# Decoder block on eight cores: softmax sums spread by one matmul with a fixed 0/1 matrix, and inverted by ScalarE as exp(-ln(sum))

## The chip, the cores and the metric

The kernel runs on all 8 cores of one Trainium2 chip. Each core has a TensorE (PE) for matmuls, a VectorE (DVE), a ScalarE (ACT), a GpSimd (POOL) and a SyncE (SP) that starts DMAs. A batch of 4 sequences is cut so that two cores share one sequence: each core returns 256 of its 512 tokens. The cores don't talk to each other. The metric is device time in microseconds (us) of the slowest core, as the median of several executions.

## The reference

```python
x = x + mamba(layernorm(x))                      # 512 tokens, width 128, inner 256, state 16
x = x + xattn(layernorm(x), ctx, ctx)            # below
x = x + moe(layernorm(x))                        # 8 experts, top 1, 128 -> 512 -> 128, ReLU

def mha(xq, xk, xv, ..., causal):                # H = 16 heads of width HD = 8
    q, k, v = project(xq), project(xk), project(xv)
    scores = q @ k.T / sqrt(8)                   # masked if causal
    w = softmax(scores, axis=-1)
    out = w @ v                                  # per head, 8 columns
    return concat_heads(out) @ Wo + bo

def xattn(x, encoder_k, encoder_v):
    h = mha(x, x, x, ..., causal=True)           # self attention, keys: 512 tokens
    return mha(h, encoder_k, encoder_v, ..., causal=False)   # cross attention, keys: 154 tokens
```

The part that the change touches is the division in `softmax`: the kernel multiplies unnormalised `exp(scores - max)` with `v`, and divides by the sum of the exponentials afterwards.

## The kernel before, in words

Everything is one straight program for each engine, written out by loops in Python; the engines meet only at semaphores (class `Signal`: `.by(instruction, step)` counts a step as done, `wait_ge(sig.sem, sig.at(step))` waits for it). No scheduler reorders anything. The stages follow one another: layernorm and Mamba (to about 104 us), self attention (to about 155 us), cross attention (to about 184 us), the experts (to the end).

In both attentions the 16 heads go in G = 4 groups of GH = 4. The queries (NQ = 256) lie along the free axis. Head c of a group has 32 partitions: the product of the probabilities with `v1a` (or `v2a`, `v2b`) puts its 8 values in partitions 32c to 32c+7, and since column HD = 8 of these matrices is one, its sum of exponentials in partition 32c+8. The argument `a` is 0 in self attention and 1 in cross attention. Before the change a group g is normalised like this:

1. DVE `take_pv` (L958) copies the product (128x256, f32) from PSUM to `ot`, which is the tensor `spa`.
2. PE `turn_sums` (L1357): two matmuls with 128 tokens of `ot` each as weights and the matrix `sum_of` (128x4, a one where row = 32c+8) as moving operand: the sums come out with tokens on partitions, 8 columns.
3. DVE `invert_sums` (L962): reciprocal of these 128x8 numbers into `rsum`, which is the tensor `u`.
4. PE `spread_sums` (L1365): eight matmuls, one for each head and half of the tokens, with one column of `rsum` broadcast to 32 as weights and the identity as moving operand. That turns each reciprocal back and spreads it over the 32 partitions of its head, in PSUM.
5. DVE `normalise` (L966): `ot` times that PSUM tile, into `on`, which is the tensor `uT`.
6. PE `project_h` (L1373) or `project_o2` (L1477) multiplies `on` with the output weights, adding up over g.

In self attention these steps are laid over the loop `for k in range(H + SUM_LAG)`, which PE, ACT and DVE all run: step k holds the maximum of head k, the scores of head k-7 (PE `scores`, L1334 and L1336; ACT `exponentials`, L711), a quarter of the product of a group (PE `times_v`, L1348), and from k = SUM_LAG = 15 on, for group g = (k-15)//4, step 2 at remainder 0, step 4 at remainder 1, step 6 at remainder 2. `scores` of a head waits for the exponentials of the head two before it; `times_v` of a group's first quarter waits for the exponentials of the group's last head. ACT's `nm_copy` (L704) hands SP a tile with the negated maxima, which SP sends into `q_stack` (L409); the scores of heads 12 to 15 wait for the last of these. In cross attention the groups come one after another at the end: PE `cross_scores`, ACT's exponentials (L735), PE `cross_times_v` (L1464, L1466), steps 1 to 6. `keep_busy(n, bank)` (L1054) issues n matmuls of zeros whose result nobody reads. All multi-pass f32 matmuls show as two records each in the trace, so L1365's eight matmuls show as x16.

Of the kernel before, what the change touches and what calls it, by code (L numbers as in the profile page):

```python
# [7 lines left out]
ALU = mybir.AluOpType  # L8
ACT = mybir.ActivationFunctionType
# [19 lines left out]
GH = 4  # L29
# [59 lines left out]
def decoder_kernel(nc, x, ctx_tokens, w_in_d, cw_row, w_xp_d, w_bc_d, w_dt_d, cols_d, rows_d, mats_d, w1_d, w2_d, b2_d, out):  # L89
    ctx = ExitStack()  # L90
    with ctx:
# [35 lines left out]
        select = sb("select", [PARTS * 2 * N, 2 * N], BF16)  # L127
        sum_of = sb("sum_of", [P, GH])
        diag_dp = sb("diag_dp", [P, DT, P])
# [191 lines left out]
        sum_ps = sig("sum_ps", [(a, g) for a in range(2) for g in range(G)])  # L321
        spread_ps = sig("spread_ps", [(a, g) for a in range(2) for g in range(G)])
        normed = sig("normed", [(a, g, s) for a in range(2) for g in range(G) for s in ("recip", "on")])
        h_ps = sig("h_ps", ["h"])
# [95 lines left out]
        def _(pool):  # L420
# [19 lines left out]
            for e in range(E):  # L440
                last = pool.memset(prefer[:, e:e + 1], float(E - e))
            one(last, "prefer")

            one(pool.memset(sum_of[:, :], 0.0), "sum0")
            one(pool.affine_select(out=sum_of[:, :], in_=sum_of[:, :], compare_op=ALU.not_equal, fill=1.0,
                                   base=-HD, pattern=[[-32, GH]], channel_multiplier=1), "sum")
            one(pool.memset(v1a[:, :, :, :], 0.0), "v1")
# [91 lines left out]
        def _(act):  # L539
# [162 lines left out]
            def nm_copy(g):  # L702
                act.wait_ge(nm_ps.sem, nm_ps.at(g))
                nm_sb.by(nc.scalar.copy(nmT[:, g, :], ps[0:PARTS * GH, 2, 0:NQ]), g)  # L704

            def exponentials(h):
                act.wait_ge(sc_ps.sem, sc_ps.at(h))
                if h >= PT_RING:
                    act.wait_ge(pv_ps.sem, pv_ps.at((0, (h - PT_RING) // GH)))
                at = (3 + 2 * (h % 2)) * BANK  # L710
                probs.by(nc.scalar.activation(pth[:, h % PT_RING, :], psf[:, at:at + CAUSAL], ACT.Exp, scale=SCALE), h)  # L711

            for k in range(H + EXP_LAG):
                if 2 <= k + 2 < H // 2:
                    to_stack("q", k + 2)
                    to_stack("k1", k + 2)
                if k % GH == 0 and 0 < k // GH <= G:
                    nm_copy(k // GH - 1)
                if 0 <= k - EXP_LAG < H:
                    exponentials(k - EXP_LAG)  # L720
            act.wait_ge(h_ps.sem, h_ps.at("h"))
            h_sb.by(nc.scalar.activation(hT[:, :], ps[:, 2, 0:NQ], ACT.Identity, bias=col("bo1")), "h")
# [7 lines left out]
            for g in range(G):  # L730
                act.wait_ge(csc_ps.sem, csc_ps.at(g))
                if g >= 2:
                    act.wait_ge(pv_ps.sem, pv_ps.at((1, g - 2)))
                at = (3 if g % 2 == 0 else 0) * BANK
                cprobs.by(nc.scalar.activation(ptc[:, g % 2, :], psf[:, at:at + CROSS], ACT.Exp, scale=SCALE), g)  # L735

            act.wait_ge(f_stat.sem, f_stat.at("ag1"))
# [23 lines left out]
        def _(dve):  # L761
# [191 lines left out]
            def take_pv(a, g):  # L953
                dve.wait_ge(pv_ps.sem, pv_ps.at((a, g)))
                if a and g >= 2:

                    dve.wait_ge(normed.sem, normed.at((a, g - 2, "on")))
                pv_sb.by(nc.vector.tensor_copy(ot[:, g % 2, :], ps[:, pv_bank(a, g), 0:NQ]), (a, g))  # L958

            def invert_sums(a, g):  # L960
                dve.wait_ge(sum_ps.sem, sum_ps.at((a, g)))
                normed.by(nc.vector.reciprocal(rsum[:, g % 2, 0:CT * GH], ps[:, pv_bank(a, g), NQ:NQ + CT * GH]), (a, g, "recip"))  # L962

            def normalise(a, g):
                dve.wait_ge(spread_ps.sem, spread_ps.at((a, g)))
                normed.by(nc.vector.tensor_tensor(on[:, g, :], ot[:, g % 2, :], ps[:, pv_bank(a, g), NQ:2 * NQ], ALU.mult), (a, g, "on"))  # L966

            for k in range(H + SUM_LAG):
                if k < H:
                    reduce_self(k)  # L970
                    if k % GH == GH - 1:
                        g = k // GH
                        max_parts(nm_split, g, s_max, s_max.at((k, CT - 1)), negm[:, g, :, :], nmr[:, g, :, :], lambda j, g=g: nmp[:, g, :, j, :])
                if 0 <= k - PV_LAG < H and (k - PV_LAG) % GH == GH - 1:
                    take_pv(0, (k - PV_LAG) // GH)
                if k >= SUM_LAG:
                    g, step = divmod(k - SUM_LAG, GH)
                    if step == 0:
                        invert_sums(0, g)
                    if step == 1:  # L980
                        normalise(0, g)
# [14 lines left out]
            for g in range(G):  # L996
                if g == 0:
                    take_pv(1, 0)
                invert_sums(1, g)
                if g + 1 < G:  # L1000
# [44 lines left out]
        def _(pe):  # L1045
# [293 lines left out]
            def times_v(g, j):  # L1339
                if j == 0:  # L1340
                    pe.wait_ge(probs.sem, probs.at(GH * g + GH - 1))
                    if g >= 2:
                        pe.wait_ge(normed.sem, normed.at((0, g - 2, "on")))
                    elif g == 1:
# [7 lines left out]

            def turn_sums(a, g):

                pe.wait_ge(pv_sb.sem, pv_sb.at((a, g)))
                for i in range(CT):
                    last = mm(ps[:, pv_bank(a, g), NQ + i * GH:NQ + (i + 1) * GH], ot[:, g % 2, tile(i)], sum_of[:, :], start=True, stop=True)  # L1357
                sum_ps.by(last, (a, g))

            def spread_sums(a, g):  # L1360

                pe.wait_ge(normed.sem, normed.at((a, g, "recip")))
                for i in range(CT):
                    for c in range(GH):
                        last = mm(ps[32 * c:32 * c + 32, pv_bank(a, g), NQ + i * P:NQ + (i + 1) * P],  # L1365
                                  rsum[:, g % 2, i * GH + c:i * GH + c + 1].to_broadcast([P, 32]), ident[:, :], start=True, stop=True)
                spread_ps.by(last, (a, g))

            def project_h(g):
                if g == 0:  # L1370
                    pe.wait_ge(nm_sb.sem, nm_sb.at(G - 1))
                pe.wait_ge(normed.sem, normed.at((0, g, "on")))
                last = mm(ps[:, 2, 0:NQ], wo[0][:, g, :], on[:, g, :], start=(g == 0), stop=(g == G - 1))  # L1373
# [11 lines left out]
            for k in range(H + SUM_LAG):  # L1385
# [15 lines left out]
                if k >= SUM_LAG:  # L1401
                    g, step = divmod(k - SUM_LAG, GH)
                    if step == 0:
                        turn_sums(0, g)
                    if step == 1:
                        spread_sums(0, g)
# [51 lines left out]
            def cross_times_v(g):  # L1458
                pe.wait_ge(cprobs.sem, cprobs.at(g))
                pe.wait_ge(nm2_sb.sem, nm2_sb.at(1))  # L1460
                if g < 2:
                    pe.wait_ge(normed.sem, normed.at((0, G - 1, "on")))
                for c in range(GH):
# [8 lines left out]
            def project_o2(g):  # L1472
                if g == 0:
                    pe.wait_ge(cprobs.sem, cprobs.at(G - 2))
                pe.wait_ge(normed.sem, normed.at((1, g, "on")))
                for t in range(CT):
# [7 lines left out]
            for g in range(G):  # L1484
                turn_sums(1, g)
                if g + 1 < G:
                    cross_times_v(g + 1)
                if g == G - 1:
                    project_o2(g - 2)
                spread_sums(1, g)  # L1490
                if g and g != G - 2:
# [112 lines left out]
```

## Time and profile before

| what | value |
|---|---|
| median of 3 runs | 221.72 us (221.03 to 222.66) |
| the profiled execution's own time | 222.22 us |
| its span, first to last instruction, slowest core (core 0) | 220.5 us |
| spans of the 8 cores | 216.6 to 220.5 us |
| PE busy | 196.7 us, 89% of the span |
| DVE, ACT, POOL busy | 134.1, 105.9, 54.8 us |

The profiled execution lasted 222.22 us, of which 1.7 us lie around the span. Times in the rows are counted from the start of the span of core 0.

### The profile page before, as it was taken

What the parts mean: (1) busy time and instruction counts of PE and PEld (TensorE: products, weight loads), DVE (VectorE), ACT (ScalarE), POOL (GpSimd) and SP (SyncE); (2) the same over time, 40 slices, a digit from 0 to 9 for tenths busy, and PEclk for the clock granted to TensorE, in tenths of its full rate; (3) what the DMA queues carried; (4) which work ended last, traced back from release to release, by engine and by line L of the source; (5) the groups of instructions that cost most, each with busy time, mean ns of one, the idle gap of its engine ahead of it and who ended that gap; (6) DMA issues with size and microseconds to landing.
All of it is one profiled execution on the core that took longest, in us unless ns stands there. A gap on an engine that the chain in (4) does not pass through costs nothing.

```text
span 220.5 us, 3707 instructions; the slowest of 8 cores (216.6 to 220.5 us)
## 1 busy us (share of the span) xinstructions
PE 196.7 (89%) x1395; PEld 132.8 (60%) x1402; DVE 134.1 (61%) x238; ACT 105.9 (48%) x230; POOL 54.8 (25%) x91
## 2 busy tenths in 40 slices
PE   7299998599989998696899899989899999999994
PEld 2186657367567876333566455654444575899994
DVE  2592598989999799955577986113386244312122
ACT  3313859939736834100488565640352601445350
POOL 6993081167782776420000000000000000000000
PEclk9769999889999999959999999999999999999999
DMA  6846980000000010052300000000000000000000
GB/s 99 226 161 183 309 268 9 1 0 0 0 0 3 21 43 3 3 57 38 33 4 3 1 4 0 4 0 3 0 3 3 1 3 0 3 0 3 0 0 24
DMA packets 5545, 8.37 MB, mean 38 GB/s; under 512 B 2247, under 2 KB 4889, under 8 KB 5145
## 3 DMA queue, kind: packets, MB, share of 16 engines
q1 hardware_dynamic: 5529, 8.15, 15.1%
q8 instruction: 11, 0.18, 0.3%
q14 instruction: 5, 0.04, 0.1%
HBM read 6.88 MB, written 0.13 MB: 32 GB/s over the span
## 4 chain that ended last, share of the span: by engine, by line
PE 64%; DVE 25%; issue 4%; DMA 4%; ACT 1%; SPq 1%; DVEq 0%; ACTq 0%
DVE hs L818 10%; PE ps L1517 7%; PE ps L1510 6%; PE ps L1134 6%; PE ps L1054 5%; PE ps L1069 4%; DVE wy L835 4%; DMA w_in<-in_w_in 4%; PE ps L1164 3%; PE ps L1348 3%; DVE negm L940 3%; PE ps L1279 3%; PE ps L1334 2%; PE ps L1305 2%; PE ps L1357 2%
## 5 line engine op out<-in xcount | busy, mean ns | idle before, releaser
L818 DVE TENSOR_TENSOR_SCAN hs<-dA,ps 128x1024 f32<-128x1024 f32 x16 | 36.4, 2279 | 3.5 <-PE ps L1134 3.5
L1134 PE MATMUL ps<-diag,uT 128*128 128x256 f32 x128 | 36.1, 409 | 1.2 <-issue 1.0
L598 ACT ACTIVATE dA<-dts,a_neg 128x255 f32<-128x255 f32 x64 | 27.0, 496 | 2.6 <-DVE hs L818 2.6
L1134 PEld LDWEIGHTS ps<-diag,uT 128*128 128x128 f32 x128 | 22.9, 199 | 5.3 <-issue 2.6
L487 POOL TENSOR_TENSOR ysum<-ysum,wy 128x512 f32<-128x512 f32 x16 | 20.3, 1272 | 10.5 <-DVE wy L835 9.9
L1054 PE MATMUL ps<-busy 128*128 128x512 bf16 x75 | 21.1, 405 | 1.7 <-DVE dA L765 1.2
L940 DVE TENSOR_REDUCE negm<-ps 128x1 f32<-128x384 f32 (+1 forms) x32 | 18.6, 618 | 4.1 <-PE ps L1306 3.9
L747 ACT ACTIVATE wy<-ps,cols 128x256 f32<-128x256 f32 x32 | 13.1, 469 | 13.0 <-PE ps L1517 11.3
L711 ACT ACTIVATE hs<-ps 128x896 f32<-128x896 f32 x16 | 14.7, 917 | 9.3 <-PE ps L1336 9.2
L835 DVE TENSOR_TENSOR wy<-hs,ps 128x1024 f32<-128x1024 f32 x16 | 19.1, 1197 | 0.0
L1517 PEld LDWEIGHTS ps<-w,wy 128*128 128x128 f32 x128 | 16.3, 192 | 0.8 <-issue 0.2
L1040 DVE SCALAR_TENSOR_TENSOR w_conv<-ps,wte,w_conv 128x128 f32<-128x128 f32 x16 | 4.9, 346 | 19.2 <-PE ps L1517 19.2
L1517 PE MATMUL ps<-w,wy 128*128 128x128 f32 x128 | 16.5, 276 | 0.0
L1510 PE MATMUL ps<-w_conv,w 128*128 128x256 f32 x64 | 16.1, 382 | 0.0
L469 POOL TENSOR_TENSOR diag<-ident,bt 128x256 f32<-128x256 f32 x16 | 10.2, 644 | 20.3 <-DVE wy L835 9.7
L1164 PE MATMUL ps<-wy,ident 128*128 128x512 f32 x22 | 13.0, 685 | 1.7 <-DVE wy L835 1.7
L1054 PEld LDWEIGHTS ps<-busy 128*128 128x128 bf16 x82 | 8.0, 104 | 9.0 <-issue 2.6
L1510 PEld LDWEIGHTS ps<-w_conv,w 128*128 128x128 f32 x64 | 11.2, 191 | 1.1
L1151 PE MATMUL ps<-bcs,select 96*128 96x256 bf16 x32 | 6.2, 276 | 6.0 <-DVE wy L835 6.0
L614 ACT ACTIVATE diag<-ident,bt 128x128 f32<-128x128 f32 x32 | 10.9, 391 | 0.1
L1069 PE MATMUL ps<-xnT,w_conv 128*128 128x256 f32 x32 | 9.1, 451 | 1.9 <-DVE w_conv L886 1.9
L1305 PE MATMUL ps<-k_stack,q_stack 89*128 89x384 bf16 (+1 forms) x32 | 10.3, 357 | 0.4 <-DVE negm L940 0.2
(227 smaller groups left out, 321.8 us busy)
## 6 DMA issues: line engine op xcount, KB each, us to landing
w<-in_w SPq DMA_DIRECT2D x2, 2048.0 KB
mats<-in_mats SPq DMA_DIRECT2D x1, 1028.0 KB, 8.8
k_stack<-parts_k SPq DMA_DIRECT2D x11, 64.0 KB
hs<-in_cw SPq DMA_DIRECT2D x1, 512.0 KB, 6.5
k_stack<-parts_k SPq DMA_DIRECT2D x9, 38.5 KB
x_tok<-in_x SPq DMA_DIRECT2D x2, 128.0 KB, 3.7
w_in<-in_w_in SPq DMA_DIRECT2D x1, 256.0 KB, 7.8
rows<-in_rows SPq DMA_DIRECT2D x1, 196.0 KB, 8.7
```

Source lines behind the costliest of these rows:

```text
L487: pool_summed.by(pool.tensor_tensor(ysum[:, :, :], so_far, new, ALU.add), (c, p, n))
L598: last = nc.scalar.activation(dA[:, order.index((c, p)) % DA_RING, d, n, 1:CH], dts[:, c, d, 1:CH], ACT.Exp, scale=a_neg[:, d, 2 * p + n:2 ...
L818: last = nc.vector.tensor_tensor_scan(hs[:, p, :, :, :].rearrange("p d n t -> p (d n t)"), dA[:, k % DA_RING, :, :, :].rearrange("p d n t ...
L835: weighed.by(nc.vector.tensor_tensor(wy[:, k % W_RING, :, :, :].rearrange("p d n t -> p d (n t)"), hs[:, p, :, :, :].rearrange("p d n t -> ...
L940: s_max.by(nc.vector.tensor_reduce(negm[:, h // GH, i, h % GH:h % GH + 1], ps[:, n % MAX_RING, 0:CH + P * (i + 1)].unsqueeze(1), AX.X, ALU ...
L1054: mm(ps[:, bank, :], busy[:, 0:P], busy[:, :], start=True, stop=True)
L1069: last = mm(ps[:, c, chunk(d)], w_conv[:, k, tile(d)], xnT[:, c * CH + k:c * CH + k + CH], start=(k == 0), stop=(k == CONV - 1))
L1134: last = mm(bank[:, :, tile(t)], uT[:, c, t, tile(d)], diag[:, k % DIAG_RING, 2 * t:2 * t + 2, :].rearrange("p n t -> p (n t)"), start=Tru ...
L1164: last = mm(two(ps[:, 5, :]), ident[:, :], wy[:, order.index((c, p)) % W_RING, :, n, :], start=(p == 0 and n == 0), stop=(p == PAIRS - 1 a ...
L1305: mm(ps[:, n % MAX_RING, 0:w], q_stack[0:KMAX, h, tile(i)], k_stack[0:KMAX, h, 0:w], start=True, stop=False)
L1510: up_ps.by(mm(ps[:, n // 2 % 4, chunk(n % 2)], w1[:, e, tile(f)], fxnT[:, :], start=True, stop=True), (e, f))
L1517: last = mm(ps[:, 4 + e % 2, tile(t)], h1[:, (e * FC + f) % H1_RING, tile(t)], w2[:, e, f, :], start=(f == 0), stop=(f == FC - 1))
```

## The change

The matrix `sum_of` becomes 128x128: column 32c+m is one at row 32c+8, for all 32 values of m. With it as weights one matmul (128x256, f32) of `ot` gives the sums already spread over each head's 32 partitions, tokens still along the free axis, so nothing is turned. ACT then reads these 128x256 sums from PSUM, writes their natural logarithm to `rsum`, and in a second instruction that waits for the first (signal `inverse`) replaces it with exp(-1 x log). DVE multiplies `ot` with `rsum` in SBUF. PE's `turn_sums`, its eight matmuls and DVE's reciprocal are gone. The matmul stands where `turn_sums` stood; ACT's pair stands at the same step k, after that step's exponentials, and in cross attention after the exponentials of group g+2 (the last two at the end).

```diff
-        sum_of = sb("sum_of", [P, GH])
+        sum_of = sb("sum_of", [P, GH, 32])
...
-            one(pool.memset(sum_of[:, :], 0.0), "sum0")
-            one(pool.affine_select(out=sum_of[:, :], in_=sum_of[:, :], compare_op=ALU.not_equal, fill=1.0,
-                                   base=-HD, pattern=[[-32, GH]], channel_multiplier=1), "sum")
+            one(pool.memset(sum_of[:, :, :], 0.0), "sum0")
+            one(pool.affine_select(out=sum_of[:, :, :], in_=sum_of[:, :, :], compare_op=ALU.not_equal, fill=1.0,
+                                   base=-HD, pattern=[[-32, GH], [0, 32]], channel_multiplier=1), "sum")
...
+            def invert_sums(a, g):
+                act.wait_ge(sum_ps.sem, sum_ps.at((a, g)))
+                if g >= 2:
+                    act.wait_ge(normed.sem, normed.at((a, g - 2)))
+                elif a:
+                    act.wait_ge(normed.sem, normed.at((0, G - 1)))
+                inverse.by(nc.scalar.activation(rsum[:, g % 2, :], ps[:, pv_bank(a, g), NQ:2 * NQ], ACT.Ln), (a, g, "ln"))
+                act.wait_ge(inverse.sem, inverse.at((a, g, "ln")))
+                inverse.by(nc.scalar.activation(rsum[:, g % 2, :], rsum[:, g % 2, :], ACT.Exp, scale=-1.0), (a, g, "exp"))
...
-            for k in range(H + EXP_LAG):
+            for k in range(H + SUM_LAG):
...
                     exponentials(k - EXP_LAG)
+                if k >= SUM_LAG and (k - SUM_LAG) % GH == 0:
+                    invert_sums(0, (k - SUM_LAG) // GH)
...
                 cprobs.by(nc.scalar.activation(ptc[:, g % 2, :], psf[:, at:at + CROSS], ACT.Exp, scale=SCALE), g)
+                if g >= 2:
+                    invert_sums(1, g - 2)
+            invert_sums(1, 2)
+            invert_sums(1, 3)
...
-            def invert_sums(a, g):
-                dve.wait_ge(sum_ps.sem, sum_ps.at((a, g)))
-                normed.by(nc.vector.reciprocal(rsum[:, g % 2, 0:CT * GH], ps[:, pv_bank(a, g), NQ:NQ + CT * GH]), (a, g, "recip"))
-
             def normalise(a, g):
-                dve.wait_ge(spread_ps.sem, spread_ps.at((a, g)))
-                normed.by(nc.vector.tensor_tensor(on[:, g, :], ot[:, g % 2, :], ps[:, pv_bank(a, g), NQ:2 * NQ], ALU.mult), (a, g, "on"))
+                dve.wait_ge(inverse.sem, inverse.at((a, g, "exp")))
+                normed.by(nc.vector.tensor_tensor(on[:, g, :], ot[:, g % 2, :], rsum[:, g % 2, :], ALU.mult), (a, g))
...
-            def turn_sums(a, g):
+            def spread_sums(a, g):
 
                 pe.wait_ge(pv_sb.sem, pv_sb.at((a, g)))
-                for i in range(CT):
-                    last = mm(ps[:, pv_bank(a, g), NQ + i * GH:NQ + (i + 1) * GH], ot[:, g % 2, tile(i)], sum_of[:, :], start=True, stop=True)
-                sum_ps.by(last, (a, g))
-
-            def spread_sums(a, g):
-
-                pe.wait_ge(normed.sem, normed.at((a, g, "recip")))
-                for i in range(CT):
-                    for c in range(GH):
-                        last = mm(ps[32 * c:32 * c + 32, pv_bank(a, g), NQ + i * P:NQ + (i + 1) * P],
-                                  rsum[:, g % 2, i * GH + c:i * GH + c + 1].to_broadcast([P, 32]), ident[:, :], start=True, stop=True)
-                spread_ps.by(last, (a, g))
+                sum_ps.by(mm(ps[:, pv_bank(a, g), NQ:2 * NQ], sum_of[:, :, :].rearrange("p c m -> p (c m)"), ot[:, g % 2, :], start=True, stop=True), (a, g))
```

How it moves instructions on PE in self attention, group g = 1 (`hs` is the tensor of the probabilities, `spa` is `ot`, `u` is `rsum`). Before:

```order
L1348 MATMUL ps<-hs,v1a 32x256 x3
L1357 MATMUL ps<-sum_of,spa 128x4 [waits pv_sb]
L1357 MATMUL ps<-sum_of,spa 128x4
L1334 MATMUL ps<-q_stack,k_stack 128x256 [waits probs]
L1334 MATMUL ps<-q_stack,k_stack 128x256 x2
L1336 MATMUL ps<-mask_k,identb 128x128
L1334 MATMUL ps<-q_stack,k_stack 128x128
L1336 MATMUL ps<-mask_k,identb 128x128
L1348 MATMUL ps<-hs,v1a 32x256 x4
L1365 MATMUL ps<-ident,u 32x128 [waits normed]
L1365 MATMUL ps<-ident,u 32x128 x7
L1334 MATMUL ps<-q_stack,k_stack 128x256 [waits probs]
```

The same place on PE after the change, where line numbers are those of the new file (L1343 and L1345 are the scores, L1357 is `times_v`, L1365 is the one matmul):

```order
L1357 MATMUL ps<-hs,v1a 32x256 x3
L1365 MATMUL ps<-spa,sum_of 128x256 [waits pv_sb]
L1343 MATMUL ps<-q_stack,k_stack 128x256 [waits probs]
L1343 MATMUL ps<-q_stack,k_stack 128x256 x2
L1345 MATMUL ps<-mask_k,identb 128x128
L1343 MATMUL ps<-q_stack,k_stack 128x128
L1345 MATMUL ps<-mask_k,identb 128x128
L1357 MATMUL ps<-hs,v1a 32x256 x4
L1343 MATMUL ps<-q_stack,k_stack 128x256 [waits probs]
```

Two turning matmuls have become one of 256 columns in the same place, and the eight between `times_v` and the next scores are gone.

The second place is ACT in self attention: L721 are the exponentials of one head each, L704 is `nm_copy`, L712 and L714 the new pair. The piece of the difference for groups 0 and 1:

```order
+L721 ACTIVATE hs<-ps 128x896 [waits pv_ps,sc_ps]
+L712 ACTIVATE u<-ps 128x256 [waits sum_ps]
+L714 ACTIVATE u<-u 128x256 [waits inverse]
 L704 CAST w_in<-ps 12x256 [waits nm_ps]
-L711 ACTIVATE hs<-ps 128x896 [waits pv_ps,sc_ps] x7
-L722 ACTIVATE dts<-ps,cols 128x256 [waits h_ps]
+L721 ACTIVATE hs<-ps 128x896 [waits pv_ps,sc_ps] x4
+L712 ACTIVATE u<-ps 128x256 [waits sum_ps]
+L714 ACTIVATE u<-u 128x256 [waits inverse]
```

Each pair stands between two heads' exponentials, the first one ahead of the last `nm_copy` as well. The third place is PE in cross attention, groups 1 and 2. Before:

```order
L1464 MATMUL ps<-hs,v2a 32x256 x3
L1466 MATMUL ps<-hs,v2b 32x256 x4
L1365 MATMUL ps<-ident,u 32x128 [waits normed]
L1365 MATMUL ps<-ident,u 32x128 x7
L1477 MATMUL ps<-mats,uT 128x128 [waits normed,cprobs]
L1477 MATMUL ps<-mats,uT 128x128
L1357 MATMUL ps<-sum_of,spa 128x4 [waits pv_sb]
L1357 MATMUL ps<-sum_of,spa 128x4
```

The same place after the change (L1460 and L1462 are `cross_times_v`, L1473 is `project_o2`):

```order
L1460 MATMUL ps<-hs,v2a 32x256 x3
L1462 MATMUL ps<-hs,v2b 32x256 x4
L1473 MATMUL ps<-mats,uT 128x128 [waits normed,cprobs]
L1473 MATMUL ps<-mats,uT 128x128
L1365 MATMUL ps<-spa,sum_of 128x256 [waits pv_sb]
```

The projection of group 0 now follows the product of group 2 directly.

## Rows read from the trace of the kernel before

**Rows 1.** The page, parts 1 and 2: busy us by engine; granted clock in tenths, 40 slices.
```profile
PE 196.7 (89%) x1395; PEld 132.8 (60%) x1402; DVE 134.1 (61%) x238; ACT 105.9 (48%) x230; POOL 54.8 (25%) x91
...
PEclk9769999889999999959999999999999999999999
```

**Rows 2.** Chain of waits in self attention: start, us, what was last.
```profile
138.09 0.44 PE ps L1365 x16
...
141.19 0.43 PE ps L1334 x3
...
142.48 0.54 PE ps L1357 x4
...
144.11 0.44 PE ps L1365 x16
...
145.72 0.63 PE ps L1373 x2
...
146.89 0.93 ACT hs L711
...
148.50 0.54 PE ps L1357 x4
...
149.60 0.48 PE ps L1365 x16
...
150.11 0.43 DVE uT L966
```

**Rows 3.** Timeline, last group of self attention: start, us, instruction, idle time before.
```profile
151.71 0.43 DVE L958 COPY spa<-ps 128x256 f32<-128x256 f32 x1 [1.18 <-PE ps L1348]
...
153.89 0.42 DVE L966 TENSOR_TENSOR uT<-spa,ps 128x256 f32<-128x256 f32 x1 [0.85 <-PE ps L1365]
154.36 0.30 PEld L1373 LDWEIGHTS ps<-uT,mats 128*128 128x128 f32 x2 [0.50 <-DVE uT L966]
...
155.10 0.47 ACT L722 ACTIVATE dts<-ps,cols 128x256 f32<-128x256 f32 x1 [7.30 <-PE ps L1373]
```

**Rows 4.** Timeline, cross attention, groups 1 to 3.
```profile
177.57 0.42 DVE L958 COPY spa<-ps 128x256 f32<-128x256 f32 x1 [0.82 <-PE ps L1466]
177.87 0.52 PEld L1477 LDWEIGHTS ps<-mats,uT 128*128 128x128 f32 x4 [0.20 <-issue]
...
178.31 0.53 PEld L1357 LDWEIGHTS ps<-sum_of,spa 128*128 128x128 f32 x4
...
179.99 0.42 DVE L958 COPY spa<-ps 128x256 f32<-128x256 f32 x1 [0.82 <-PE ps L1466]
...
182.27 0.42 DVE L966 TENSOR_TENSOR uT<-spa,ps 128x256 f32<-128x256 f32 x1 [0.95 <-PE ps L1365]
```

**Rows 5.** ACT's instructions by form: busy us, mean ns; idle time before.
```profile
L642 ACT ACT_TABLE_LOAD x1 | 1.3, 1283 | 0.0
L583 ACT ACTIVATE spa<-spa 128x512 f32<-128x512 f32 x2 | 1.3, 630 | 0.1
```

**Rows 6.** Timeline, ACT's logarithm and exponential of the last layernorm.
```profile
184.82 0.30 ACT L545 ACTIVATE frs<-fmv,eps 128x2 f32<-128x2 f32 x1 [8.10 <-DVE fmv L774]
185.14 0.20 ACT L547 ACTIVATE frs<-frs 128x2 f32<-128x2 f32 x1
```

**Rows 7.** Timeline, negated maxima on SP, their first use, exponentials of head 13.
```profile
119.53 18.50 SPq L409 DMA_DIRECT2D q_stack<-w_in  x4
...
122.16 0.27 PEld L1334 LDWEIGHTS ps<-q_stack,k_stack 92*128 92x128 bf16 x3
...
137.33 0.70 SPq L409 DMA_DIRECT2D q_stack<-w_in  x1
...
143.57 0.92 ACT L711 ACTIVATE hs<-ps 128x896 f32<-128x896 f32 x1 [0.82 <-PE ps L1336]
```

**Rows 8.** Stretches: us, PE, PEld, DVE, ACT, POOL busy; then PEclk, DMA share, GB/s.
```profile
92.00:94.00 2.00, 0.41 (x4) 0.12 (x2) 2.00 (x2) 0.26 (x1) 1.40 (x2) 0.81 0.11 30
...
158.00:160.00 2.00, 1.28 (x18) 0.73 (x19) 1.08 (x2) 1.07 (x2) 0.00 (x0) 1.00 0.00 0
```

More of the change, by code:

```diff
@@ L321, in decoder_kernel @@
         sum_ps = sig("sum_ps", [(a, g) for a in range(2) for g in range(G)])
-        spread_ps = sig("spread_ps", [(a, g) for a in range(2) for g in range(G)])
-        normed = sig("normed", [(a, g, s) for a in range(2) for g in range(G) for s in ("recip", "on")])
+        inverse = sig("inverse", [(a, g, s) for a in range(2) for g in range(G) for s in ("ln", "exp")])
+        normed = sig("normed", [(a, g) for a in range(2) for g in range(G)])
         h_ps = sig("h_ps", ["h"])
@@ L955, in take_pv @@
                 if a and g >= 2:
-                    dve.wait_ge(normed.sem, normed.at((a, g - 2, "on")))
+                    dve.wait_ge(normed.sem, normed.at((a, g - 2)))
                 pv_sb.by(nc.vector.tensor_copy(ot[:, g % 2, :], ps[:, pv_bank(a, g), 0:NQ]), (a, g))
-            def invert_sums(a, g):
-                dve.wait_ge(sum_ps.sem, sum_ps.at((a, g)))
-                normed.by(nc.vector.reciprocal(rsum[:, g % 2, 0:CT * GH], ps[:, pv_bank(a, g), NQ:NQ + CT * GH]), (a, g, "recip"))
             def normalise(a, g):
-                dve.wait_ge(spread_ps.sem, spread_ps.at((a, g)))
-                normed.by(nc.vector.tensor_tensor(on[:, g, :], ot[:, g % 2, :], ps[:, pv_bank(a, g), NQ:2 * NQ], ALU.mult), (a, g, "on"))
+                dve.wait_ge(inverse.sem, inverse.at((a, g, "exp")))
+                normed.by(nc.vector.tensor_tensor(on[:, g, :], ot[:, g % 2, :], rsum[:, g % 2, :], ALU.mult), (a, g))
             for k in range(H + SUM_LAG):
@@ L977, in _ @@
                     g, step = divmod(k - SUM_LAG, GH)
-                    if step == 0:
-                        invert_sums(0, g)
                     if step == 1:
@@ L998, in _ @@
                     take_pv(1, 0)
-                invert_sums(1, g)
                 if g + 1 < G:
@@ L1342, in times_v @@
                     if g >= 2:
-                        pe.wait_ge(normed.sem, normed.at((0, g - 2, "on")))
+                        pe.wait_ge(normed.sem, normed.at((0, g - 2)))
                     elif g == 1:
@@ L1371, in project_h @@
                     pe.wait_ge(nm_sb.sem, nm_sb.at(G - 1))
-                pe.wait_ge(normed.sem, normed.at((0, g, "on")))
+                pe.wait_ge(normed.sem, normed.at((0, g)))
                 last = mm(ps[:, 2, 0:NQ], wo[0][:, g, :], on[:, g, :], start=(g == 0), stop=(g == G - 1))
@@ L1403, in _ @@
                     if step == 0:
-                        turn_sums(0, g)
-                    if step == 1:
                         spread_sums(0, g)
@@ L1461, in cross_times_v @@
                 if g < 2:
-                    pe.wait_ge(normed.sem, normed.at((0, G - 1, "on")))
+                    pe.wait_ge(normed.sem, normed.at((0, G - 1)))
                 for c in range(GH):
@@ L1474, in project_o2 @@
                     pe.wait_ge(cprobs.sem, cprobs.at(G - 2))
-                pe.wait_ge(normed.sem, normed.at((1, g, "on")))
+                pe.wait_ge(normed.sem, normed.at((1, g)))
                 for t in range(CT):
@@ L1484, in _ @@
             for g in range(G):
-                turn_sums(1, g)
+                spread_sums(1, g)
                 if g + 1 < G:
@@ L1489, in _ @@
                     project_o2(g - 2)
-                spread_sums(1, g)
                 if g and g != G - 2:
```

## The prediction

> **What bounds the kernel now.** The page's first part says that PE is busy for 89% of the span and ACT for 48% [rows 1]. An average over stages decides nothing, so I read the chain of waits next, in the two stretches that the change touches. From 138 to 148 us, the middle of self attention, the chain is PE all the way: the eight spreading matmuls stand on it twice, 0.44 us each, the turning matmuls once with 0.54, and ACT only once, at the end, with head 15's exponentials [rows 2]. So in groups 0 and 1 PE's instructions bound, one after the other. From 148.5 us on that changes: after the turning of group 2 the chain soon goes through the spread to DVE's multiplication and from there to the projection [rows 2], and group 3 is a ladder in which DVE's copy, PE, DVE and PE wait for each other [rows 3]. There only the latency of the ladder counts. In cross attention both kinds occur: PE is late once, in group 2, and the last group is a ladder again [rows 4]. Everything ahead of 135 us, and the experts after 184 us, hold nothing of the change but the building of `sum_of`.
>
> **The spreading matmuls in groups 0 and 1 of self attention.** They vanish, and nothing takes their place between `times_v` and the next scores. Two times 0.44 us of chain [rows 2]: -0.88. This holds as long as ACT, which gets the work, does not become late itself. What ACT gets: a logarithm and an exponential of 128x256, f32. The trace has this form at 128x512, with 0.630 us [rows 5], and at 128x2, with 0.20 us [rows 6], which makes 0.20 + 254 x (0.43/510) = 0.41 us for 256 columns; the upper bound is the 0.47 of a 128x256 activation that reads PSUM and takes a bias column [rows 3], the lower one 0.35. Between a logarithm and the exponential waiting for it lie 0.02 us (184.82 + 0.30 to 185.14) [rows 6]. With 0.05 to the waiting DVE (as from DVE's end at 154.31 to PE at 154.36 [rows 3]) the pair is 0.41 + 0.02 + 0.41 + 0.05 = 0.89 us, with ends 0.77 and 1.01.
>
> The gap of 0.02 is worth a look at the Trainium skill: "ScalarE: Activation LUTs", section "What ACT_TABLE_LOAD costs", says that consecutive activations overlap by about 93 ns. The row with the semaphore between the two shows a gap and no overlap; by the page each pair would be about 0.11 us shorter, and since three pairs stand on the path (below), an estimate by it ends 0.3 us below mine.
>
> Who queues behind the pair on ACT? In group 1, the exponentials of head 13. The one matmul starts where turning did, at 142.48, less 0.44 for group 0: 142.04. Its result reaches ACT 0.74 after its start (154.36 to 155.10, a matmul of the same form that waits for DVE [rows 3]), so the pair runs from 142.78 to about 143.65. Head 13 would have been ready at 143.57 - 0.44 = 143.13 [rows 7], so it is 0.5 late and ends at 144.6. The one that waits for it is the scores of head 15, which start some 0.6 ahead of the exponentials at 146.89 [rows 2], less 0.88: 145.4. It hides with 0.8 us to spare. In group 0 the pair also stands ahead of the last `nm_copy`, whose tile SP sent at 137.33 [rows 7] and which the scores of head 12 need at 141.19 [rows 2], now 140.75. Delayed by 0.5 it leaves at 137.85 with 2.9 us in hand; the first such tile was sent at 119.53 and used at 122.16, after 2.6 us [rows 7], so this is hidden too, but by little.
>
> **One matmul for two.** On PE it takes the place of the turning, 0.54 us in the chain [rows 2]. The nearest row is the projection in self attention, one f32 matmul of 128x256 with fixed weights that waits for DVE: 0.63 on the chain, of which some 0.1 is its own start [rows 2]. I take 0.54, so zero, with -0.1 and +0.1 as ends, on about five of the eight places.
>
> **The ladders.** Before, from the end of DVE's copy to the multiplication: group 3 of self attention 152.14 to 153.89, 1.75 us [rows 3]; last group of cross attention 180.41 to 182.27, 1.86 us [rows 4]. After: from DVE's end to ACT by way of one f32 matmul of 256 columns 0.79 us (154.31 to 155.10 [rows 3]), and the pair 0.89: 1.68. That is -0.07 and -0.18. Group 2 of self attention has the turning at 148.50 and the multiplication at 150.11 [rows 2], 1.61 from start to start; after, 0.74 + 0.89 = 1.63: 0. Together -0.25. A short reciprocal, the eight matmuls and two hand-overs go, two activations of 32 times the reciprocal's width come, and they nearly cancel. With the pair's two ends (0.12 us either way) on three ladders this is -0.6 to +0.1. The multiplication itself reads SBUF now and PSUM before; I take 0.42 us for both.
>
> **Group 2 of cross attention.** In groups 0 to 2 the spreading runs beside DVE's next copy, and its removal alone gives nothing there. Only in group 1 does it push something: the projection of group 0 starts at 177.87, and the turning of group 2 behind it at 178.31, while DVE's copy was done at 177.99 [rows 4]. Now the projection follows `cross_times_v` 0.44 earlier, and the one matmul can start at 178.04, bound by the copy: -0.27. Its ends are 0 and -0.44. ACT's exponentials of group 3 now stand behind the pair of group 0 and come at most 0.89 us later; PE wants them only after this matmul, so the whole step of group 2 covers them.
>
> **What costs nothing.** DVE's eight reciprocals between two ladders, since DVE idles there. On POOL two of the instructions that build constants at the start are wider (128x128 rather than 128x4); POOL's idle time between these and its first diagonal covers that, and without it the few tenths of a microsecond would come on top.
>
> **Sum.** -0.88 + 0 - 0.25 - 0.27 = -1.4 us. The profiled execution took 222.22 us (span 220.5 and 1.7 around it); it would take 220.8. The median of the runs is 221.72, 0.5 less, so I predict 220.3, or -0.6%. The bounds of the terms add up to -2.4 and -0.2 (219.3 to 221.5). About 1% (2.2 us) is what a measurement of this kernel tells from no change.
>
> **Rival 1: the matmuls count everywhere.** If all eight spreads are worth their 0.44 us, because what I take for cover (DVE's copy in cross attention, ACT in the ladders) moves up as well, the gain is 3.5 us: 218.2. For it: PE is busy nearly without a gap there. Against: in the ladders PE waits for DVE for 0.50 us [rows 3], and these waits don't shrink with its work.
>
> **Rival 2: ACT takes the place.** If the pair is late by more than the 0.8 us of slack, exponentials come late in groups 0 and 1 and return the 0.88 there, while the ladders stay as they are: 221.72 - 0.5 = 221.2. It decides when a pair costs 1.7 us rather than 0.9, or when the tile for `q_stack` lands later than 2.9 us after its start.
>
> **Rival 3, on the slower side: PE's clock falls.** PE has fewer instructions to fill its waits in the two endings. The granted clock fell to 0.81 in a stretch of 2 us in which PE was busy for 0.41 [rows 8], and one of the 40 slices, 5.5 us, stands at 5 tenths, the 1.2 GHz level [rows 1]. Such a slice at 156 or 184 us costs half of it, 2.8 us: 220.3 + 2.8 = 223.1. Against it: PE was busy for only 1.28 of 2 us at 158 us, with the clock at 1.00, its 2.4 GHz level [rows 8], and the endings keep `keep_busy`, so that I expect PE busy for 1.3 us or more in any 2 us. [...]
>
> **Rival 4: table loads.** If each logarithm and each exponential needed its own table, there would be 16 loads of 1.28 us [rows 5], 20.5 us, nearly all on the path: about 241. The softplus takes its exponential and logarithm with 0.1 us idle in all ahead of them [rows 5], and the new kernel is built with three loads, as before. The Trainium skill says as much ("ScalarE: Activation LUTs", section "Table sets: the hidden batching unit": one named set holds both functions), and the trace agrees.
>
> **How the numbers follow.** Forecast 0.58, rival 1 0.15, rival 2 0.17, rival 3 0.08, rival 4 0.02. The range goes from rival 1 to between rivals 2 and 3 with the runs' scatter: 218.3 to 222.6. Faster by over 1% means below 219.5: rival 1 and the lowest part of the forecast, 0.23. Slower by over 1% means above 223.9: rival 4, rival 3 if it comes twice, and what I don't see, 0.06. The rest, 0.71, is within 1%.
>
> **What would show it.** In the new profile: PE's records with 128x32 f32 weights from `u` gone; the time from head 8's scores to head 15's shorter by 0.9; in the last group of each attention 1.6 to 1.8 us from DVE's copy to its multiplication, with two activations of about 0.41 in it; the wait for the copy ahead of the matmul in group 2 of cross attention; clock at 1.00 from 105 us on. I am wrong if the activations take more than 0.5 or don't start 0.02 after each other, or if PE waits for ACT between heads 9 and 14.

## The result and the profile after

The new kernel takes 221.12 us (median of 12 runs, 220.30 to 222.16) against 221.92 us for the kernel before on the same chip (12 runs, 221.03 to 222.66): a ratio of 0.9963 with a 95% interval of 0.9946 to 0.998, so 0.8 us less, with 0.4 and 1.2 as ends. A second series gave 0.9953 (0.993 to 0.9976). The profiled execution took 221.12 us, with 219.3 of span on its slowest core. The page, parts 1 and 2, of the kernel after:

```profile
PE 193.8 (88%) x1258; PEld 127.9 (58%) x1258; DVE 133.1 (61%) x230; ACT 111.9 (51%) x246; POOL 55.0 (25%) x91
...
PEclk9769999889999999958999999999999999999999
```

PE lost 2.9 us of busy time and ACT gained 6.0 [rows 1]; the time moved by far less than either. The slow slice of the clock is where it was, in the Mamba stage, and none came at 156 or 184 us. The chain of waits in self attention:

```profile
138.03 0.43 PE ps L1343 x3
...
141.99 0.63 PE ps L1365 x2
...
146.04 0.93 ACT hs L721
...
147.65 0.64 PE ps L1365 x2
...
148.31 0.39 ACT u L712
148.70 0.02 issue
148.73 0.42 ACT u L714
...
149.18 0.44 DVE uT L978
```

The two entries of 0.44 us of the spreading matmuls [rows 2] are gone. The one matmul stands at 141.99 with 0.63, where turning had 0.54. The ladder of group 2 is now read off entry by entry: PE 0.64, logarithm 0.39, exponential 0.42, multiplication. ACT has no other entry ahead of 148 us than head 15's exponentials, as before. The timeline of the last group of self attention (start, us, instruction, idle time before it):

```profile
150.78 0.42 DVE L974 COPY spa<-ps 128x256 f32<-128x256 f32 x1 [1.18 <-PE ps L1357]
...
151.26 0.70 PE L1365 MATMUL ps<-spa,sum_of 128*128 128x256 f32 x2
...
151.99 0.38 ACT L712 ACTIVATE u<-ps 128x256 f32<-128x256 f32 x1 [2.85 <-PE ps L1365]
152.41 0.42 ACT L714 ACTIVATE u<-u 128x256 f32<-128x256 f32 x1
152.86 0.42 DVE L978 TENSOR_TENSOR uT<-spa,u 128x256 f32<-128x256 f32 x1 [1.65 <-ACT u L714]
```

From the copy's end (151.20) to the multiplication 1.66 us, against 1.75 [rows 3]. In cross attention DVE's rows show the rhythm of the groups. Two starts of before that [rows 4] don't have, and then all four of after:

```profile
172.34 0.42 DVE L958 COPY spa<-ps 128x256 f32<-128x256 f32 x1 [3.54 <-PE ps L1466]
175.42 0.42 DVE L958 COPY spa<-ps 128x256 f32<-128x256 f32 x1 [0.82 <-PE ps L1466]
```

```profile
171.32 0.42 DVE L974 COPY spa<-ps 128x256 f32<-128x256 f32 x1 [3.54 <-PE ps L1462]
174.48 0.42 DVE L974 COPY spa<-ps 128x256 f32<-128x256 f32 x1 [2.74 <-PE ps L1462]
...
176.73 0.42 DVE L974 COPY spa<-ps 128x256 f32<-128x256 f32 x1 [1.49 <-PE ps L1462]
...
178.98 0.42 DVE L974 COPY spa<-ps 128x256 f32<-128x256 f32 x1 [1.49 <-PE ps L1462]
...
181.05 0.42 DVE L978 TENSOR_TENSOR uT<-spa,u 128x256 f32<-128x256 f32 x1 [1.32 <-ACT u L714]
```

Copy to copy: before 3.08, 2.15 and 2.42 us, after 3.16, 2.25 and 2.25. The third step, where I had forecast -0.27, won 0.17, and the other two lost 0.18 together: nothing is left. Only the last ladder gained, 1.86 [rows 4] to 1.65. The chain of waits shows what fills the steps of 2.25 us:

```profile
174.48 0.44 DVE spa L974
...
174.96 0.70 PE ps L1365 x2
175.66 0.57 PE ps L1460 x8
176.23 0.43 PE ps L1462 x8
176.66 0.64 PE ps L1473 x4
177.30 0.60 PE ps L1365 x2
```

The copy, the one matmul and the two parts of the product with `v2a` and `v2b` make up a step. In group 2 the copy (done at 177.15) and the projection of group 0 end within 0.1 us of each other: the timeline has the matmul at 177.21, 0.06 behind the copy, and the chain, which names one of the two, puts it down to the projection.

**How small differences can be read.** The slowest core's span scatters by 1 us and more, but not in this part. From PE's first maximum-score matmul of self attention to five later events, the median of the 8 cores is (us; single cores lie within about 0.04 of it):

| kernel | projection, group 3 | first cross scores | last multiplication | first expert matmul | PE's end |
|---|---|---|---|---|---|
| before | 44.06 | 58.63 | 71.98 | 77.33 | 107.30 |
| after | 43.08 | 57.64 | 70.80 | 76.16 | 106.13 |
| after_again | 43.10 | 57.66 | 70.82 | 76.19 | 106.15 |

That first matmul itself starts anywhere between 106.4 and 110.3 us on the cores of before and after. So the change is worth 1.17 us, and 0.98 of it is there by the last projection of self attention. I compare the experiments by "PE's end", beside the device time.

### The profile page after: what moved, and what is told of

Read it like the earlier page. It is cut to its first block, busy times and chain, and to the rows that moved or that the text cites. A ratio compares the mean times of both kernels' runs of the same rounds, so it can differ in the third digit from the quotient of the medians.

```text
span 219.3 us, 3440 instructions; the slowest of 8 cores (215.5 to 219.3 us)
## 1 busy us (share of the span) xinstructions
PE 193.8 (88%) x1258; PEld 127.9 (58%) x1258; DVE 133.1 (61%) x230; ACT 111.9 (51%) x246; POOL 55.0 (25%) x91
## 4 chain that ended last, share of the span: by engine, by line
PE 62%; DVE 25%; issue 4%; DMA 3%; ACT 2%; SPq 1%; DVEq 0%; ACTq 0%
DVE hs L834 10%; PE ps L1512 7%; PE ps L1505 6%; PE ps L1143 6%; PE ps L1063 5%; PE ps L1078 4%; DVE wy L851 4%; DMA w_in<-in_w_in 3%; PE ps L1173 3%; DVE negm L956 3%; PE ps L1288 3%; PE ps L1357 3%; PE ps L1343 2%; PE ps L1314 2%; PE ps L1365 2%
## 5 line engine op out<-in xcount | busy, mean ns | idle before, releaser
L1063 PE MATMUL ps<-busy 128*128 128x512 bf16 x82 | 22.6, 402 | 1.2 <-DVE dA L781 1.2
L721 ACT ACTIVATE hs<-ps 128x896 f32<-128x896 f32 x16 | 14.6, 915 | 7.1 <-PE ps L1345 7.0
L974 DVE COPY spa<-ps 128x256 f32<-128x256 f32 x8 | 3.4, 425 | 15.8 <-PE ps L1462 9.3
```

The lines of the kernel that those rows point to most:

```text
L1063: mm(ps[:, bank, :], busy[:, 0:P], busy[:, :], start=True, stop=True)
```

## The experiments

Each edit is to the kernel after, ratios are to the kernel before on the same chip, and "trace" is PE's end against that of after (106.13).

**self_only**: the change in self attention alone; cross attention is turned, inverted by DVE and spread as before.

```diff
-                spread_sums(1, g)
+                turn_cross(g)
...
+                spread_cross(g)
```

> The new scheme in self attention only; cross attention inverts and spreads as before. Theory A (the gain is PE's in groups 0 and 1 of self attention, then a little on each ladder; in cross attention the dearer matmul and the shorter last ladder nearly cancel): by the traces 0.96 us of the 1.16 come before cross attention, so 0.95 us faster than the kernel before, 0.2 slower than the full change, and in its trace 180.4-like times from DVE's last copy of cross attention to its multiplication of 1.86 us again. Theory B (each removed spread is worth its 0.44 us wherever it stands): half of the gain is lost here, so it is 0.6 faster than before. Theory C (the gain in the traces is scatter between cores): no steady difference to the kernel before at either place.

Trace: 106.33, 0.97 below before, so self attention holds 0.97 of the 1.17. The device time doesn't show it: 221.94 us, ratio 1.0 (0.998 to 1.0019). The slowest core's span is 219.3 us on average, 0.9 below before's, but the time around it, 1.73 to 1.92 us in the other kernels, is 2.0 to 3.6 here. **self_only_again** repeats the same kernel on another occasion.

> The kernel with the new scheme in self attention only, again. It had a span 0.9 us shorter than the kernel before, but 2.7 us rather than 1.8 around the span. If that is a property of the kernel, it shows again (2.0 to 3.6 around the span, ratio 1.00); if it was that chip or job, the time around the span is 1.8 and the ratio 0.996.

Trace 106.34; device 221.63 us, 0.9978 (0.9954 to 1.0002), with 1.7 to 3.3 us around the span. So the longer time around the span shows again, as something of this kernel, and the ratio lies between the two expected. What this time is, I can't say; it stays open. The trace within the span is the same both times.

**eight_self**: after, with eight matmuls of the spreading's form put back where PE had it in groups 0 and 1, fed by `ident`, so that they wait for nothing; their result is never read.

```diff
+                    if step == 1 and g < 2:
+                        eight(1)
```

> The changed kernel, with eight f32 matmuls of the old spread's shape (identity columns as weights, result never read) put back at the old place in groups 0 and 1 of self attention. Theory A: PE bounds there, so each set costs its 0.44 us: 0.88 slower than the full change, about 0.3 faster than the kernel before; head 15's exponentials start 0.88 later. Rival (ACT's pair bounds these groups already): the matmuls hide behind the pair, under 0.3 us for both.

Device 221.81 us, 1.0 (0.9982 to 1.0019). Trace 107.02, +0.89; head 15's exponentials start 36.67 us after the first maximum-score matmul, against 35.78 after and 36.59 before. Its chain of waits has the two matmul groups back, and the rest as after:

```profile
138.65 0.44 PE ps L1370 x16
...
144.75 0.44 PE ps L1370 x16
...
147.53 0.93 ACT hs L721
```

The device can't tell this kernel from the one before any more; the trace leaves 0.28 of the 1.17. So the 0.88 is PE time, and not something else in the new order.

**eight_cross**: the same matmuls in groups 0 and 2 of cross attention, behind `cross_times_v` of the next group.

```diff
+                if g in (0, 2):
+                    pe.wait_ge(cprobs.sem, cprobs.at(G - 1 if g else G - 2))
+                    eight(2 if g else 5)
```

> The changed kernel, with such a set of eight matmuls put back at the old place in groups 0 and 2 of cross attention, beside DVE's copy of the next group (PE waits there for 0.55 us in the changed kernel). Theory A: they take 0.44 us of a wait of 0.55, so 0 to 0.1 us in all. Theory B (they count everywhere): 0.9 us slower than the full change.

Device 221.0 us, 0.9951 (0.9936 to 0.9966). Trace 106.15, +0.02. The timeline shows why:

```profile
173.90 0.62 PE L1370 MATMUL ps<-ident 128*32 128x128 f32 x16
174.15 0.42 DVE L974 COPY spa<-ps 128x256 f32<-128x256 f32 x1 [2.74 <-PE ps L1468]
...
174.63 0.70 PE L1365 MATMUL ps<-spa,sum_of 128*128 128x256 f32 x2
```

The eight are over while DVE still copies, and the one matmul starts 0.06 after the copy, with them or without (174.90 to 174.96 after). The same eight matmuls cost 0.44 each time in one place and 0.01 in the other: rival 1 falls. (Groups 1 and 3 of cross attention were not tried this way.)

**pair_cover**: a second exponential and logarithm, into a scratch tile, inside ACT's pair in groups 0 and 1 of self attention, where the pair is meant to be covered.

```diff
+                if a == 0 and g < 2:
+                    more.by(nc.scalar.activation(scratch[:, :], rsum[:, g % 2, :], ACT.Exp, scale=-1.0), (a, g, 0))
+                    act.wait_ge(more.sem, more.at((a, g, 0)))
+                    more.by(nc.scalar.activation(scratch[:, :], scratch[:, :], ACT.Ln), (a, g, 1))
+                    act.wait_ge(more.sem, more.at((a, g, 1)))
```

> The changed kernel, with a second exponential and logarithm (to a scratch tile) put between the pair's two in groups 0 and 1 of self attention, 0.84 us more for ACT in each. The result is the same. Theory A: ACT has about 0.8 us to spare in both, so 0.1 us in all; in group 0 nm_copy and the tile that SP sends come 0.84 later, and the scores of head 12 may wait up to 0.4 us for it: 0 to 0.5 us slower than the full change. Rival (what ACT does between two heads' exponentials comes out at the end): 1.7 us slower.

Device 221.0 us, 0.994 (0.9918 to 0.9962). Trace 106.25, +0.12 for two extra pairs. Even a pair of 1.7 us is nearly hidden. Where the 0.12 arises, its timeline shows:

```profile
139.21 0.70 SPq L411 DMA_DIRECT2D q_stack<-w_in  x1
...
141.27 0.22 PEld L1350 LDWEIGHTS ps<-q_stack,k_stack 92*128 92x128 bf16 x3 [0.20 <-DMA q_stack<-w_in]
...
145.06 0.43 DVE L985 TENSOR_TENSOR uT<-spa,u 128x256 f32<-128x256 f32 x1 [3.23 <-ACT u L721]
...
145.54 0.30 PEld L1378 LDWEIGHTS ps<-uT,mats 128*128 128x128 f32 x2 [0.52 <-DVE uT L985]
```

In group 0 nothing is lost. The tile for `q_stack` leaves 0.9 us later than in after, counted from the first maximum-score matmul, and the scores of head 12 start 30.39 us after that matmul on every core, against 30.37 to 30.39 in after. The idle 0.20 ahead of their weight load, which the row puts down to the DMA, stands in after's trace too (as "issue"). So the tile is usable at most 2.06 us after it was sent, and of the 2.9 us that I gave it at least 0.9 are slack. The loss is in group 1, and in a place that neither the forecast nor rival 2 looked at: the projection of group 1 waits for DVE's multiplication, and so for the pair. It starts at 34.65 on the median core, against 34.54 in after, and head 15's exponentials come 0.11 later. Rival 2 has its point of decision about where I put it, but neither its path nor its price of 0.88.

**pair_ladder**: the same extra pair in the three ladders (groups 2 and 3 of self, group 3 of cross attention).

> The same extra 0.84 us on ACT, but in the three places where the pair stands on the path by theory A: groups 2 and 3 of self attention and group 3 of cross attention. Theory A: 3 x 0.84 = 2.5 us slower than the full change. Rival (PE's or DVE's other work covers part of the ladders): under 1.5 us.

Device 223.78 us, 1.0068 (1.0044 to 1.0093). Trace 108.83, +2.70, that is 0.90 per pair. Group 3 of self attention:

```profile
153.50 0.42 ACT scratch L717
153.92 0.02 issue
153.94 0.42 ACT scratch L719
...
154.39 0.42 ACT u L721
```

Each activation of 128x256 from SBUF is 0.42 on the chain with 0.02 behind it, for the exponential (L717, L721) as for the logarithm (L719); there is no overlap where the second waits for the first. In the ladder an extra pair counts in full, 0.90, and where it is covered it costs 0.00 (group 0) and 0.11 (group 1).

**recip**: DVE inverts the 128x256 sums itself, straight from PSUM, instead of ACT's pair.

```diff
-                dve.wait_ge(inverse.sem, inverse.at((a, g, "exp")))
+                dve.wait_ge(sum_ps.sem, sum_ps.at((a, g)))
+                inverse.by(nc.vector.reciprocal(rsum[:, g % 2, :], ps[:, pv_bank(a, g), NQ:2 * NQ]), (a, g))
+                dve.wait_ge(inverse.sem, inverse.at((a, g)))
```

> The one matmul stays, but DVE inverts: its reciprocal reads the 128x256 spread sums in PSUM, and ScalarE's pair is gone. This measures what the wide reciprocal costs DVE. From the kernel before, a reciprocal of 8 columns takes 208 ns and other instructions of 16 columns 170, some 5 ns more a column: an estimate of 1.5 us for 256 columns, against 0.87 for ScalarE's pair. Theory A: each of the three ladders is 0.6 us longer, 1.9 us slower than the full change. Rival (DVE inverts at the pace of its multiplication, 0.42 us): 0.45 x 3 = 1.3 us faster than the full change.

Device 226.84 us, 1.021 (1.0184 to 1.0235). Trace 112.79, +6.66 where I expected 1.9. My miss: I priced only the ladders. By the milestones +2.0 falls in self attention, +3.0 between the first cross scores and the last multiplication, and the last 1.7 behind it. The end of cross attention in its timeline, and three stretches (us, PE, PEld, DVE, ACT, POOL busy, granted clock), on core 7, the slowest:

```profile
181.62 1.75 DVE L962 RECIPROCAL u<-ps 128x256 f32<-128x256 f32 x1
183.40 0.42 DVE L964 TENSOR_TENSOR uT<-spa,u 128x256 f32<-128x256 f32 x1
```

```profile
184.00:186.00 2.00, 0.59 (x4) 0.40 (x4) 1.92 (x2) 0.00 (x0) 0.00 (x0) 1.00 0.00 0
186.00:188.00 2.00, 1.99 (x8) 1.09 (x9) 1.16 (x5) 0.00 (x0) 0.00 (x0) 0.68 0.00 0
188.00:190.00 2.00, 2.00 (x6) 0.76 (x5) 0.90 (x3) 0.50 (x2) 0.00 (x0) 0.50 0.00 0
```

A reciprocal of this width takes 1.75 us, twice ACT's pair, and DVE becomes the bound of cross attention (1.92 of 2 us). After the stretch in which PE mostly waits (0.59 busy) the granted clock leaves 1.00, and it stands at 0.50, the 1.2 GHz level, from 188 to 190 us. This happens on five of the eight cores. Cores 2, 5 and 6 keep 1.00, though up to the last multiplication all eight agree to 0.03 us; on core 2:

```profile
184.00:186.00 2.00, 0.60 (x4) 0.40 (x4) 1.92 (x2) 0.00 (x0) 0.00 (x0) 1.00 0.00 0
186.00:188.00 2.00, 1.99 (x11) 1.23 (x12) 1.16 (x5) 0.00 (x0) 0.00 (x0) 1.00 0.00 0
```

These three reach their first expert matmul 81.14 to 81.16 us after the first maximum-score matmul, the other five after 82.81 to 82.84. So the 1.7 us behind cross attention are the clock's, and the wide reciprocal itself costs 5.0. Rival 3's mechanism exists, at 1.7 us rather than its 2.8, and why it takes some cores and not others stays open. The change doesn't bring it: after has 1.48 us of PE at 152 to 154 us and 1.45 at 173 to 175, with the clock at 1.00:

```profile
152.00:154.00 2.00, 1.48 (x7) 0.69 (x6) 0.42 (x1) 0.79 (x2) 0.00 (x0) 1.00 0.00 0
...
173.00:175.00 2.00, 1.45 (x19) 0.47 (x18) 0.52 (x2) 1.57 (x4) 0.00 (x0) 1.00 0.00 0
```

**early**: in self attention the one matmul goes ahead of the `times_v` calls of its step, since it waits only for DVE's copy.

```diff
+                if k >= SUM_LAG and (k - SUM_LAG) % GH == 0 and k < PV_LAG + H:
+                    spread_sums(0, (k - SUM_LAG) // GH)
```

> The changed kernel, with the one matmul of groups 0 to 2 of self attention moved ahead of the first quarter of the next group's product, where PE waits 0.65 us for head 15's exponentials in group 2. Theory A: the ladder of group 2 starts 0.7 us earlier, but three quarters of the product (0.57 each) now stand between it and its projection, so the projection of group 2 comes 0.4 us earlier and all after it: 0.4 faster than the full change, 1.2 faster than before. Rival (the ladder of group 3 counts from the last product alone, and PE is full between): no gain, within 0.1.

Device 220.04 us, 0.9909 (0.9881 to 0.9937). Trace 105.47, -0.66, more than I had forecast. The ladder of group 2 now runs beside the products:

```profile
147.61 1.50 PE L1357 MATMUL ps<-hs,v1a 128*32 128x256 f32 x24
...
148.58 0.42 DVE L978 TENSOR_TENSOR uT<-spa,u 128x256 f32<-128x256 f32 x1 [1.66 <-ACT u L714]
...
149.69 0.43 PE L1357 MATMUL ps<-hs,v1a 128*32 128x128 f32 x8
```

The three quarter products that stand between took 1.50 us, where I had counted three times 0.57. The last quarter of a group has only 128 query columns (the last row shows such a quarter, that of group 3) and takes 0.36 on the chain, the other two 0.57 each. That is 0.21 of the 0.26 by which the forecast fell short.

**cross_pipe**: in cross attention the one matmul and the projection of a group each move one product later on PE, and ACT makes all four groups' exponentials before its pairs.

```diff
+            cross_times_v(1)
+            spread_sums(1, 0)
+            cross_times_v(2)
+            spread_sums(1, 1)
+            cross_times_v(3)
+            project_o2(0)
```

> The changed kernel with cross attention in another order: PE does the product of group g+1 ahead of the one matmul of group g (also the product of group 3 ahead of the first projection), and ACT takes all exponentials ahead of the first pair. Then PE no longer waits for each copy and the products are done sooner. By the rows of the changed kernel (product 1.05 us, one matmul 0.6, pair 0.85, copy and multiplication 0.42 each) the last projection starts 1.5 us earlier: 1.5 faster than the full change if theory A (the cycle copy, matmul, product is the bound there) holds. Rival (ACT and the two copies of spa bound it, since the copy of group 2 waits for the multiplication of group 0): 0.5 us or less.

Device 219.63 us, 0.9883 (0.9857 to 0.9908). Trace 104.86, -1.27. This breaks the loop in which copy, matmul, both parts of the product and the next copy wait for each other, 2.25 us a turn; how much of it is PE's new order and how much ACT's was not tried apart. What holds the copies now is the multiplication two groups before: the copy of group 2 (shown) comes 0.10 behind the multiplication of group 0, after which it stands in DVE's program and whose buffer of `ot` it needs, though its product was done a microsecond earlier.

```profile
175.45 0.43 DVE L976 TENSOR_TENSOR uT<-spa,u 128x256 f32<-128x256 f32 x1 [1.63 <-ACT u L714]
...
175.98 0.43 DVE L972 COPY spa<-ps 128x256 f32<-128x256 f32 x1
```

**both**, early and cross_pipe together, beside **after_again**, the kernel after once more:

> Both orders together: the one matmul of groups 0 to 2 of self attention ahead of the next quarter product, and the reordered cross attention. By the traces of the two alone, 0.65 us came before cross attention and 1.3 us within it; they lie in different stages, so theory A adds them: 1.95 faster than the full change, 3.1 us faster than the kernel before (ratio 0.986). Rival (the two share one slack): no more than 2.5 us faster than before.

> The full change unaltered, on the same chip as the other two. Theory A: 1.17 us faster than the kernel before from the first head of self attention to the end, with the time around the span at the kernel before's 1.8: ratio 0.9947. Rival (the 0.8 measured first is all there is): 0.9965.

both: 218.58 us, 0.9844 (0.9826 to 0.9861), trace 104.19, -1.94, the sum of the two (1.93). It is the fastest version, 1.6% below before where the change itself is 0.4%. after_again: 220.93 us, 0.9953 (0.993 to 0.9976), between the two expected, and the interval holds both.

## Why the prediction was right, and where it missed

The places that count and those that don't were as described, but one term was mis-sized: the one matmul, put at nothing, costs 0.35 us in four places, and the ladders gave back 0.13 of it. The forecast was -1.4 us, the traces give -1.17, the device -0.8 (0.4 to 1.2), and 221.12 us lies 0.8 above the 220.3, of which 0.2 is that this series' kernel before stood at 221.92. That the time fell into 218.3 to 222.6 proves little by itself, since no change at all (221.92) lies there too; the terms below are what was tested. (The terms' upper ends add up to -0.28 and not to -0.2.)

- **Spreading matmuls in groups 0 and 1: -0.88.** Shown. Head 15's exponentials come 0.81 earlier, which is -0.88 and the next point's +0.07; eight_self puts back 0.89.
- **One matmul for two: 0, with 0.1 as its end.** This is the term that was mis-sized, though within its end. The nearest row was the projection, 0.63 on the chain, and I took off 0.1 for its own start, which no row showed; the trace has 0.63 to 0.64 behind another product, the row as it stood. It costs 0.07 in group 1 of self attention and, by the copies' rhythm, 0.08 and 0.10 in groups 0 and 1 of cross attention, and 0.10 more in group 2 there (below).
- **Ladders: -0.25.** They gave -0.38: group 2 of self attention -0.08 (1.61 to 1.53, from matmul to multiplication), group 3 -0.09, cross group 3 -0.21. I had 0.89 for the pair with its hand-over; it is 0.87 (151.99 to 152.86). From DVE's end to ACT it is the 0.79 of the estimate in group 3 (151.20 to 151.99), but in group 2 the matmul reaches ACT after 0.66 (147.65 to 148.31) rather than 0.74.
- **Gap or overlap between activations.** The ladders show 0.02 to 0.03 us of gap between the logarithm and the exponential that waits for it. The Trainium skill's 93 ns of overlap ("ScalarE: Activation LUTs", "What ACT_TABLE_LOAD costs") does appear in the same trace, but behind the pair: head 13's exponentials, which don't wait for it, start at 143.39, 0.10 ahead of the pair's end at 143.49. ACT's timeline in group 1:

```profile
143.07 0.42 ACT L714 ACTIVATE u<-u 128x256 f32<-128x256 f32 x1
143.39 1.86 ACT L721 ACTIVATE hs<-ps 128x896 f32<-128x896 f32 x2
```

- **Group 2 of cross attention: -0.27.** It gave -0.17. The step went from 2.42 to 2.25 and not to the 2.15 of the step before it in the old kernel: it fell into the 2.25 us loop of copy, matmul and products, in which the longer matmul counts. That the copy bounds the matmul there is only half shown, since the projection ends at the same moment and the trace has no wait for the copy in this group, which I had named as a sign.
- **ACT's cover.** Held: between heads 9 and 14 PE has no wait for ACT that it didn't have before (a weight load for the product of group 2 waits 0.22 us for head 11's exponentials, in both kernels). Head 13's exponentials start at 143.39, 0.3 later than the 143.13 at which I had them ready, where I had allowed 0.5. pair_cover shows that a doubled pair costs nothing in group 0 and 0.11 in group 1. The tile had more room than I thought, and what ends the cover is a wait that I hadn't named, the projection of group 1 for its own group's pair.
- **Rivals.** 1 falls by eight_cross and by self_only (0.2 of the gain lies in cross attention), 2 by pair_cover, 4 by the form rows below (nothing of a load ahead of them), and 3 didn't occur: clock at 1.00 in both endings, though it does in recip, on five cores of eight.

ACT's two forms after, with count, busy us, mean ns and idle time before:

```profile
L714 ACT ACTIVATE u<-u 128x256 f32<-128x256 f32 x8 | 3.3, 416 | 0.3
L712 ACT ACTIVATE u<-ps 128x256 f32<-128x256 f32 x8 | 3.1, 384 | 7.9 <-PE ps L1365 7.8
```

Sum of the measured terms: -0.88 + 0.07 - 0.38 + 0.18 - 0.17 = -1.18, against -1.17 in the milestones. That the device time shows 0.8 rather than 1.2 stays open; its interval, 0.4 to 1.2, just holds the traces' value.

## What to carry to other kernels

Ask of each place whether an engine's queue or a chain of hand-overs ends last: eight matmuls were worth 0.44 us in one stage and 0.01 in the next, and an extra pair of activations between nothing and 0.90. When a nearest row exists for a new operation, take it as it stands and don't shave it; and ask of every product how wide it is before taking one price for all. And where a change frees one step of a loop, compute the loop's length with the new latencies; here, reordering the queues of PE and ACT around the same instructions gave 1.94 us more, where the change had given 1.17.

## What was unexpected of the hardware

DVE's reciprocal goes by width far more steeply than its copy: 0.21 us for 128x8 (before, L962) and 1.75 for 128x256 f32, against 0.42 for a copy of the wide shape, so that a logarithm and an exponential on ACT (0.384 and 0.416 us) are twice as fast. The same waits of PE brought the clock down on five cores and left it at 1.00 on three, 1.7 us apart. And in the profiled executions of before and after nearly all of the cores' scatter arises before self attention begins (106.4 to 110.3 us), while everything behind it repeats to 0.04 us on every core.
